# Attention on TensorE: P*V in two 64-row passes around the scores, and projection matmuls in every second step

## The diff under test

Each P*V of 128 contraction rows becomes two passes. One pass multiplies rows 0 to 63 for one head and rows 64 to 127 for the other head, in alternation, so the two halves of the array write different PSUM banks; the other pass takes the remaining two quarters. As a rule the first pass of step m stands ahead of `scores(m + 2)` and the second behind it; at a block's start both are later. TensorE waits, ahead of a second pass, until its own earlier passes have ended. The number of P*V matmuls doubles, with 64 rows each instead of 128. From step 16 on the jobs of steps n and n+1 (n even) are issued together in step n+1, behind both passes; evictions follow the job's new last step.

```diff
+for _n in range(16, NSTEP, 2):
+    _parts = FILL.pop(_n, []) + FILL.pop(_n + 1, [])
+    _one = []
+    for _j, _lo, _hi in _parts:
+        if _one and _one[-1][0] == _j:
+            _one[-1] = (_j, _one[-1][1], _hi)
+        else:
+            _one.append((_j, _lo, _hi))
+        JEND[_j] = max(JEND[_j], _n + 1) if JEND[_j] in (_n, _n + 1) else JEND[_j]
+    if _one:
+        FILL[_n + 1] = _one
...
-PV_AT = {}
-for _n in range(NSTEP + 2):
-    _b, _kt = _n // NT, _n % NT
-    if _b == 0 or _kt < 2 or _kt > 4 or _n >= NSTEP:
-        PV_AT[_n] = [_n - 2] if _n >= 2 else []
+PV_PRE, PV_POST = {}, {}
+for _m in range(NSTEP - 2):
+    _b, _kt = _m // NT, _m % NT
+    if _b and _kt == 0:
+        at_pre, at_post = [], [_m + 3, _m + 4]
+    elif _b and _kt == 1:
+        at_pre, at_post = [_m + 3], [_m + 3]
+    elif _b and _kt == 2:
+        at_pre, at_post = [_m + 3], [_m + 3]
     else:
-        PV_AT[_n] = {2: [], 3: [_n - 3], 4: [_n - 3, _n - 2]}[_kt]
+        at_pre, at_post = [_m + 2], [_m + 2]
+    for _n in at_pre:
+        PV_PRE.setdefault(_n, []).append(_m)
+    for _n in at_post:
+        PV_POST.setdefault(_n, []).append(_m)
...
-            def pv(n):
+            def pv_ready(n):
                 b, kt = n // NT, n % NT
-                g, qc, hp = block_of(b)
                 e.wait_ge(exp_done, n + 1)
                 if kt == 0 and b:
                     e.wait_ge(nrm, NRM_READ[b - 1])
                 if kt % 2 == 0 and b in (0, 8, 16, 18):
-                    evicted(e, JIDX["V", g, kt // 2])
+                    evicted(e, JIDX["V", block_of(b)[0], kt // 2])
+
+            def pv_matmul(n, half, t, r0, rows, first, last):
+                b, kt = n // NT, n % NT
+                g, qc, hp = block_of(b)
+                h = 2 * (hp if b < SPLIT else t // 2) + half
+                return e.matmul(ps_pv[:, half, t * 65:t * 65 + 65],
+                                PT[r0:r0 + rows, n % 4, half * 512 + t * 128:half * 512 + (t + 1) * 128],
+                                va[r0:r0 + rows, g % 2, kt, h * 65:h * 65 + 65],
+                                start=(kt == 0 and t == 0 and first), stop=(kt == NT - 1 and t == 3 and last),
+                                skip_group_check=True, tile_position=(r0, 0))
+
+            passes, seconds = {}, {}
+
+            def pv_pass(n, swap):
+                done = n in passes
+                passes[n] = True
+                if not done:
+                    pv_ready(n)
+                for t in range(4):
+                    pv_matmul(n, swap, t, 0, 64, not done, done)
+                    i = pv_matmul(n, 1 - swap, t, 64, 64, not done, done)
+                if done:
+                    seconds[n] = True
+                    i.then_inc(pv_done, 1)
+                else:
+                    i.then_inc(pv_half, 1)
+
+            def passes_before(n):
+                e.wait_ge(pv_half, len(passes))
+                if seconds:
+                    e.wait_ge(pv_done, len(seconds))
+
+            def pv(n):
+                pv_ready(n)
                 for half in range(2):
                     for t in range(4):
-                        h = 2 * (hp if b < SPLIT else t // 2) + half
-                        i = e.matmul(ps_pv[:, half, t * 65:t * 65 + 65],
-                                     PT[:, n % 4, half * 512 + t * 128:half * 512 + (t + 1) * 128],
-                                     va[:, g % 2, kt, h * 65:h * 65 + 65],
-                                     start=(kt == 0 and t == 0), stop=(kt == NT - 1 and t == 3),
-                                     skip_group_check=True)
+                        i = pv_matmul(n, half, t, 0, 128, True, True)
                 i.then_inc(pv_done, 1)
 
             for n in range(-1, NEND):
+                for m in PV_PRE.get(n, ()):
+                    pv_pass(m, n % 2)
                 if 0 <= n < NSTEP:
                     scores(n)
+                if n in PV_POST:
+                    passes_before(n)
+                for m in PV_POST.get(n, ()):
+                    pv_pass(m, 1 - n % 2)
+                if n in (NSTEP, NSTEP + 1):
+                    pv(n - 2)
                 for j, lo, hi in FILL.get(n, ()):
                     job_part(j, lo, hi)
-                for m in PV_AT.get(n, ()):
-                    pv(m)
```

More of the change, by code:

```diff
@@ L344, in build_nc @@
         rope = sem("rope")
-        sc_done, exp_done, pv_done, nrm = map(sem, ("sc_done", "exp_done", "pv_done", "nrm"))
+        sc_done, exp_done, pv_half, pv_done, nrm = map(sem, ("sc_done", "exp_done", "pv_half", "pv_done", "nrm"))
         wq_dve = sem("wq_dve")
```

## The program it belongs to

```python
# x: (8, 2048, 1024), 16 heads of 64
xq, xk, xv = (x @ w.T + b  for w, b in (wq, wk, wv))        # then split in heads
xq, xk = rope(xq), rope(xk)
attn = softmax(q @ k.T / 8)
x = layernorm(x + attn @ v)
y = quantize_e4m3(x) @ quantize_e4m3(weight).T + bias
x = layernorm(x + y)
```

## The kernel as it stood

| | |
|---|---|
| time, median of 3 | 647.8 us (647.04 to 647.93) |
| profiled execution | 649.48 us, span of its slowest core 647.9 us |
| TensorE matmul busy | 595.8 us (92%), 6656 matmuls |
| TensorE weight load busy | 337.0 us (52%) |
| ScalarE busy | 523.4 us (81%), of which exponentials 501.0 us |
| VectorE busy | 369.5 us (57%) |
| P*V matmuls | 4096, scores 896 of 512 columns and 256 of 256 |

### Profiler output for the unedited kernel

The page is one execution under the profiler, slowest core; times in us unless marked ns, Lnnn a source line. Parts: engine busy times, 40 slices in busy tenths (PEclk is TensorE's granted clock), DMA queues, the critical chain, the costliest instruction groups (busy, mean ns, idle before and its releaser), DMA issues.

```text
span 647.9 us, 18765 instructions; the slowest of 8 cores (640.1 to 647.9 us)
## 1 busy us (share of the span) xinstructions
PE 595.8 (92%) x6656; PEld 337.0 (52%) x6656; DVE 369.5 (57%) x794; ACT 523.4 (81%) x590; POOL 29.8 (5%) x50
## 2 busy tenths in 40 slices
PE   2699999999999999999999999899998998999943
PEld 0356555666555556665567555455554554555521
DVE  0246455655688886225562565854484447668474
ACT  0245899999999999999877789899998998899710
POOL 4000100000000000000000000110000100110000
PEclk9799999999999999999999999999998999899986
DMA  7999900111231110011200000142012400442324
GB/s 126 173 220 336 222 29 8 34 34 37 51 80 34 38 33 17 3 14 22 51 3 1 2 3 3 33 76 91 35 48 53 99 34 34 99 99 68 100 65 130
DMA packets 12472, 42.66 MB, mean 66 GB/s; under 512 B 1760, under 2 KB 1888, under 8 KB 11488
## 3 DMA queue, kind: packets, MB, share of 16 engines
q0 software_dynamic: 6480, 27.27, 21.4%
q1 hardware_dynamic: 5904, 14.20, 6.3%
HBM read 43.56 MB, written 8.39 MB: 80 GB/s over the span
## 4 chain that ended last, share of the span: by engine, by line
PE 75%; DVE 7%; ACT 6%; issue 6%; DMA 5%; DVEq 0%; POOL 0%; ACTq 0%; POOLq 0%; SPq 0%
PE ps_sc L511 19%; PE ps_j L465 19%; PE ps_pv L540 17%; PE ps_j L475 9%; PE ps_j L494 8%; ACT PT L570 6%; PE ps_sc L523 3%; DMA bv_s<-bvrep 2%; DMA wq<-wqg 2%; DVE on_s L680 1%; PE ps_j L485 1%; DVE bn L717 1%; DMA xr<-bfrep 1%; DVE bn L718 1%; DVE zf L641 0%
## 5 line engine op out<-in xcount | busy, mean ns | idle before, releaser
L570 ACT ACTIVATE PT<-ps_sc 128x1024 bf16<-128x1024 f32 x512 | 501.0, 1024 | 59.8 <-PE ps_sc L511 42.4
L540 PEld LDWEIGHTS ps_pv<-va,PT 128*128 128x128 bf16 x4096 | 186.9, 98 | 78.2 <-issue 12.5
L540 PE MATMUL ps_pv<-va,PT 128*128 128x65 bf16 x4096 | 204.4, 194 | 5.3 <-DVE on_s L680 3.7
L511 PE MATMUL ps_sc<-qT,kT 64*128 64x512 bf16 x896 | 175.6, 388 | 7.5 <-DVE qT L665 3.3
L465 PE MATMUL ps_j<-xT,wk 128*128 128x512 bf16 x256 | 78.3, 397 | 15.0 <-DMA xT<-xTc 12.8
L494 PE MATMUL ps_j<-wfq,yqT 128*128 128x512 bf16 x256 | 76.2, 402 | 6.9 <-DVE zf L641 5.6
L465 PE MATMUL ps_j<-xT,wq 128*128 128x512 bf16 x256 | 80.9, 389 | 0.0
L475 PE MATMUL ps_j<-wv,xT 128*128 128x256 bf16 x512 | 77.5, 282 | 0.0
L511 PEld LDWEIGHTS ps_sc<-qT,kT 64*128 64x128 bf16 x896 | 44.1, 93 | 40.5 <-issue 19.0
L626 DVE TENSOR_TENSOR va<-ps_j,bv_s 128x512 bf16<-128x512 f32 x32 | 22.1, 693 | 68.2 <-PE ps_j L475 42.0
L475 PEld LDWEIGHTS ps_j<-wv,xT 128*128 128x128 bf16 x512 | 42.7, 100 | 29.3 <-issue 24.4
(11 more groups left out here) (55 smaller groups left out, 308.3 us busy)
## 6 DMA issues: line engine op xcount, KB each, us to landing
xr<-x POOLq DMA_DIRECT2D x4, 2048.0 KB, 54.9
xr<-bfrep POOLq DMA_DIRECT2D x16, 512.0 KB, 5.2
out<-zf SPq DMA_DIRECT2D x16, 512.0 KB, 2.7
wst<-wfh SPq DMA_DIRECT2D x16, 256.0 KB, 2.6
xT<-xTc POOLq DMA_DIRECT2D x3, 1024.0 KB, 30.5
wk<-wkg POOLq DMA_DIRECT2D x8, 256.0 KB, 4.7
wq<-wqg POOLq DMA_DIRECT2D x8, 256.0 KB, 8.9
wv<-wvg POOLq DMA_DIRECT2D x4, 512.0 KB, 8.6
```

The source lines that it names most:

```text
L511: i = e.matmul(ps_sc[:, n % 2, half * 512:(half + 1) * 512], kT[r0:r0 + 64, g % 2, hp, kt * 128:(kt + 1) * 128], qT[r0:r0 + 64, q_block(2 ...
L540: i = e.matmul(ps_pv[:, half, t * 65:t * 65 + 65], PT[:, n % 4, half * 512 + t * 128:half * 512 + (t + 1) * 128], va[:, g % 2, kt, h * 65: ...
L570: e.activation(PT[:, n % 4, :], ps_sc[:, n % 2, :], AF.Exp, bias=SHIFT, scale=0.125).then_inc(exp_done, 1)
```

## Measured

The kernel now needs 14.0% more time.

| | before | after |
|---|---|---|
| time, median of 4 | 647.42 us | 738.01 us (736.21 to 738.56) |
| ratio | | 1.140, 95% interval 1.138 to 1.142 |
| span of the profiled core | 647.9 us | 737.0 us |
| matmuls | 6656 | 10736 |
| ScalarE busy | 523.4 us (81%) | 521.6 us (71%) |

What follows compares the result with a forecast made beforehand. ScalarE was taken as nearly gapless from 200 to 300 us, TensorE as setting the pace from 300 to 600. Savings of about 5, about 10 and 2 or 3 us, less 4, took 13 to 14 off 647.8: 634 us, range 622 to 652.

Steps and rivals of the forecast that it cites:

- the new waits of TensorE on its own first passes: Ahead of second P*V passes: a cost within the 4 us taken off the gain, shared with ScalarE starving behind doubled job chunks.
- ScalarE starved behind doubled job chunks: Jobs issued in every second step: a cost within the same 4 us taken off for TensorE's new waits.
- The strongest way to the other side: P*V: unpaired or issue-limited 64-row matmuls cost 0.48 instead of 0.24 us a step; about 700 us; slower had 0.14.
- each step's share of the saved switches: TensorE, 64-row to 128-row changes: two switches of four removed per two steps, at 0.11 us each, saving 0.11 us a step.
- For the 47 steps from 300 us: 300 to 360 us, where TensorE sets the pace: saved switches give about 5 us.
- For the 240 us from there: 360 to 600 us, some 218 steps: saving would be 24 us, but ScalarE's idle time limits it to about 10.
- 22 idle us: ScalarE's idle time from 360 to 600 us, taken as what stops the 24 us saving, leaving about 10.

## Afterwards

### Why the prediction was wrong

**The main cause: waits of TensorE on itself.** The forecast was 634 us, a gain of some 13 us, with 4 us taken off for "the new waits of TensorE on its own first passes" and for unevenness together. That term failed: the waits cost 53.5 us of the 90.6 by which the kernel became slower. With both passes on the same pairing of row halves and PSUM banks, so that no wait is needed, and with as many matmuls, the kernel took 684.5 us instead of 738.0; with the second, long fulfilled wait dropped and the first kept it took 706.4. So 31.7 us are the second wait's alone. The other 21.9 are those of the first wait together with the change of banks, which no run separates. The trace agrees step by step: from the start of the scores to the first matmul of the second pass are 0.42 us with two waits, 0.32 with one, 0.21 with none. The forecast priced the waits at next to nothing, at most 4 us. The first stands right behind the scores and waits for matmuls issued just ahead of them, whose end (202.67 us) comes only 0.05 us before the scores have streamed through (202.72, an estimate from their 512 columns at 2.4 GHz). And a wait, fulfilled or not, holds back the weight load behind it: that load began 0.39 us after the scores with two waits, 0.29 with one, and together with them with none.

**The second cause: the start of each block.** The same 4 us were also to cover ScalarE starved behind doubled job chunks. How a block starts was not looked at. At a block's start, P*V waits for VectorE to read the banks of the last block. Before the change a step's jobs stood ahead of that wait and filled it. The change puts the passes ahead of the jobs and doubles the jobs behind them, so TensorE stands still, then works through the chunk, and the fifth step's scores are late. The interval from the fourth to the fifth exponential rose from 35.3 to 74.6 us, summed over 31 blocks, and was still 66.5 without the waits. With the waits kept and the jobs back in every step it was 54.0, so 20.6 us of the rise came with the doubling. With the jobs of the fourth step put back ahead of the pass it was 45.8, and the kernel fell from 684.5 to 667.1 us, so 17 us are shown to be the order of jobs and pass. On the profiled cores the intervals from fourth to fifth exponential fell by 20.7 us and the others grew by 6.7. Freeing ScalarE's buffer a step earlier gave 2 us: the buffer is not the cause.

**What was right: the pairs.** The strongest way to the other side was said to be that 64-row matmuls don't pair, or that their issue is the limit, at about 700 us. They pair: eight pairs take 0.25 us, where eight 128-row matmuls took 0.24, and with 4080 more matmuls, and the saved switches against them, the intervals outside the block starts summed to 506.8 us in the kernel without waits, against 505.0 before. The Trainium skill, "TensorEngine Tiling (Array Packing)", section Key Properties, says that different tiles can load weights and multiply in parallel; the trace agrees, by these 0.25 us. The kernel was slower than the forecast's worst case, 700 us, for another reason than the one it named. Issue was no limit in the plain steps; the single stalls told of under the sum may be a mild form of it.

**What was right: the price of a switch.** The forecast put each step's share of the saved switches between 64-row and 128-row matmuls at 0.11 us. With the two passes kept and the jobs back in every step, the intervals outside the block starts grew by 0.097 us each (551.6 to 596.5 us over 464, in one execution of each). The same section of the Trainium skill says that a change of tiling mode drains the engine; the trace agrees that a switch costs time, 0.1 us a step for half of its switches; what TensorE does in that time it doesn't show. Grouping the jobs is worth this only where all else is in 64-row form: with P*V left in 128 rows, the same grouping made the kernel 0.5% slower (651.3 us), since no switch goes away.

**What the saving was worth.** For the 47 steps from 300 us about 5 us were forecast. Without waits, the intervals outside the block starts took 56.2 us against 61.3 in steps 256 to 303 (315 to 381 us in the kernel before), and 53.1 against 57.6 in the steps that ran from 300 to 360 us: about those 5 us. For the 240 us from there about 10 us were forecast. The forecast counted 218 steps in them, and the trace has 212, which changes little. None of the 10 came: from step 304 on 219.3 us against 215.9. ScalarE had 22 idle us in those 240, and the forecast took them for time that TensorE could give back. Of what took their place one part can be read: stalls of TensorE, told of below, sum to 5.0 us from step 304 on, on the profiled core of the kernel without waits. The grouping alone, with P*V in 128 rows, took 213.7 us there, so it isn't to blame by itself. A first pass of P*V ahead of the scores can make these wait for an exponential; how much that took was not separated.

**The sum.** From 647.4 to 738.0 us: 53.5 for the waits with the change of banks, 17.4 for the order at the block start, and about 19 that stay when both are gone (667.1 us against 648.0 of the kernel before on the same chip, where it ran 0.6 us longer). On the profiled core 10.5 us of these are still in the intervals from fourth to fifth exponential and 8.5 in the others (513.5 against 505.0). Part of it the trace can place, though no run tells the cause: stalls in which TensorE neither works nor stands at a recorded wait. Here is one, of 2.25 us:

```profile
79.05 0.70 PE L565 MATMUL ps_pv<-va,PT 64*128 64x65 bf16 x16
...
82.00 0.39 PE L535 MATMUL ps_sc<-qT,kT 64*128 64x512 bf16 x2 [2.25 <-issue]
```

Counted from 0.3 us up and between 30 and 690 us, such stalls sum to 11.2 us on the profiled core of that run and to 9.1 us on the mean of its eight cores. The mean is 5.9 us without waits and with the jobs behind the pass, 2.9 with one wait, 1.5 in the changed kernel, and nothing in the two kernels whose P*V has 128 rows. Removing the waits gave some of its gain back in this way. How much of the 11.2 us reached the time was not measured.

### What to carry to other kernels

Splitting a matmul into halves of the array's rows cost next to nothing here in TensorE's matmul time (0.25 us against 0.24), and keeping neighbours in one row form saved about 0.1 us for each exposed switch; but look first at what keeps the halves apart. A wait of TensorE on its own last matmuls, with the change of banks that it guards and behind something as short as 0.2 us of scores, took 0.10 us, as much as one such switch, and a second wait another 0.11 us though it was fulfilled long ago: merge them, or arrange the banks so that none is needed. Twice as many short matmuls also mean a longer stream of instructions, and stalls came with it. When work is moved across a wait on another engine, list which instructions used to stand ahead of it, since they were what hid it.

### What the hardware showed that was not expected

- A fulfilled wait on a second semaphore took TensorE 0.11 us between two matmuls (medians 0.425 against 0.318 us from scores to pass), and 31.7 us over 478 of them.
- From the end of a matmul (202.67 us) to the next matmul that waits for it (202.93) were 0.26 us with two wait instructions between, though the scores between had streamed by about 202.72 (512 columns at 2.4 GHz, an estimate).
- With no wait between them, the weight load of a 64-row pass started at the same hundredth of a microsecond as the 512-column scores in the same rows (231.85), and its matmul 0.21 us later, as soon as these had streamed.
- With P*V in 64-row form TensorE stalled for 0.3 to 2.8 us at the same places of its instruction stream on core after core. With the waits gone and the jobs ahead of the pass in each block's fourth step, the traces of six cores hold the same number of TensorE's records, 23,123. All 47 stalls of those six stand a whole number of 256 records apart (behind 1211, 1467, 6075, 8891, 16059 and others). With 128-row P*V, about 15,000 records, there was none of 0.3 us or more. That the next stretch of instructions came late would fit, but it is not shown.
